# A two-layer macaron transformer on one core: where the last mixings lie, and how three side banks of PSUM are given out

### What is the reference?

```python
x = x + 0.5 * experts(norm(x))        # layer 0: router of 3 matmuls, 8 experts, top 2, capacity 80
x = x + attention0(norm(x))           # 16 heads of 8, causal
x = x + 0.5 * experts(norm(x))
x = x + 0.5 * mixing(norm(x))         # layer 1
x = x + attention1(norm(x))           # 16 heads of 8, block mask
x = x + 0.5 * mixing(norm(x))         # the last mixing

def mixing(x):
    x_prev = shifted_by_one_token(x)
    xr = mu_r * x + (1 - mu_r) * x_prev
    xk = mu_k * x + (1 - mu_k) * x_prev
    return sigmoid(xr @ W_r.T) * (square(relu(xk @ W_k.T)) @ W_v.T)
```

### What was edited?

It has two parts. The last mixings (those after the attention of layer 1) of the batches 0, 1, 2 and 3 (2 and 3 are `BACK + 2` and `BACK + 3` in layer 1) get other places in the line of ticks and, in part, other scratch: that of batch 0 computes in `dispt[1]`, that of batch 1 in `work`, those of batches 2 and 3 in `rh1` and `rh2`. Choice, dispatch and router of stretches m = 5, 6 and 7 begin with the first tick of their stretch. And the three side banks are given to all side steps alike: each new fill takes the bank whose last content was closed first in the order of the plan, and one that is filled in parts stays open until its last part.

```diff
-        xdiff, xk, xr, kact, rtan = ([d[:, i, :] for d in dispt] for i in range(SC))
-        rv = xdiff
+        def scratch(r, s):
+
+            if r == (0, 1):
+                at = dispt[1] if s == 0 else work[:, :].rearrange("p (i t) -> p i t", i=SC)
+            elif r == (BACK + 2, 1):
+                return [rh1[:, i, :] for i in range(NC)] + [rh2[:, 0, :]]
+            else:
+                at = dispt[s]
+            return [at[:, i, :] for i in range(SC)]
...
+        FOREVER = 10 ** 6
...
-            middle = last_tick - 22 if m > 1 else -1
+            middle = {1: -1, 7: last_tick - 20}.get(m, last_tick - 22)
             mixed = m in (3, 5, 6, 7)
-            leading = {5: last_mixing(0, 0, PAIR), 6: last_mixing(0, 1, 1), 7: last_mixing(BACK + 2, 0, PAIR)}.get(m, [])
-            at = first_tick
-            if leading:
-                at = first_tick + (5 if m != 6 else 0)
-                lay(at, at + 4, leading)
-                if m in (5, 6):
-                    ticks[at + 5, 1].append(("fill", BACK + 4 + m - 5))
+            if m == 5:
+                lay(ready(6) + 2, ready(6) + 6, last_mixing(0, 0, PAIR))
+                ticks[ready(6) + 7, 1].append(("fill", BACK + 4))
+                lay(ready(7) + 3, ready(7) + 7, last_mixing(0, 1, PAIR))
+                ticks[ready(7) + 8, 1].append(("fill", BACK + 5))
+            if m == 7:
+                lay(middle + 2, middle + 9, last_mixing(BACK + 2, 0, 0))
+                lay(ready(11) + 2, ready(11) + 8, last_mixing(BACK + 2, 1, 0))
             early = experts_norm(m + 1, 0) if m + 1 < len(EXPERTS_OF) and m != 5 else []
-            start = first_tick if not leading else at + 4
-            lay(start, middle, (choice(m, 0) if m > 1 else []) + dispatch(m, 0) + interleave(turned(m, 0), early))
-            lay(first_tick if m != 6 else at + 7, middle, (experts_norm(m, 1) if m in (1, 6) else []) + router(m, 1))
+            lay(first_tick, middle, (choice(m, 0) if m > 1 else []) + dispatch(m, 0) + interleave(turned(m, 0), early))
+            lay(first_tick, middle, (experts_norm(m, 1) if m in (1, 6) else []) + router(m, 1))
...
-        lay(first_tick, first_tick + 6, last_mixing(BACK + 2, 1, 1))
         for a in range(12, INSTANCES):
-            lay(max(ready(a) + 1, first_tick + 7), min(ready(a) + NH - 1, LAST), last_mixing(batch_of(a) - a % PAIR, a % PAIR, a % PAIR))
+            lay(max(ready(a) + 1, first_tick + 2), min(ready(a) + NH - 1, LAST), last_mixing(batch_of(a) - a % PAIR, a % PAIR, a % PAIR))
...
-        fills = []
+        ROOMS = 3
+        nth, count = {}, [0] * ROOMS
+        closed, at = [-1] * ROOMS, 0
         for _, _, steps in plan:
             for step in steps:
-                if step[0] in FILLS and (step[0] not in PARTS or step[-1] == 0):
-                    fills.append(whole(step))
-        nth, count = {}, [0, 0]
-        for step in fills:
-            if aside(step):
-                nth[step] = 2, count[1]
-                count[1] += 1
-            else:
-                nth[step] = count[0] % 2, count[0] // 2
-                count[0] += 1
+                if step[0] not in FILLS:
+                    continue
+                at += 1
+                if whole(step) not in nth:
+                    i = min(range(ROOMS), key=lambda i: closed[i])
+                    nth[whole(step)] = i, count[i]
+                    count[i] += 1
+                i = nth[whole(step)][0]
+                closed[i] = at if step[0] not in PARTS or step[-1] == PARTS[step[0]] - 1 else FOREVER
...
                     def mixed(r, s):
                         d = mixed_in[r, s]
+                        xdiff, xk, xr, _, _ = scratch(r, s)
+                        if (r, s) == ((0, 1), 1):
+                            dve.wait_ge(*full("dt", 5, 1, SC - 1))
                         dve.wait_ge(*took("turn", d, ("mixing", *r, s)))
```

More of the change, by code:

```diff
@@ L712, in macaron @@
         x_parked = {i: sem(f"x_parked_{i}") for i in PARKED}
-        filled = sem_ring("filled", 3)
-        taken = sem_ring("taken", 3)
+        filled = sem_ring("filled", ROOMS)
+        taken = sem_ring("taken", ROOMS)
         dve_chain = sem("dve_chain")
@@ L993, in mix_keys @@
                         act.wait_ge(*full("ck", r, s))
-                        act.activation(kact[s], bank(room("ck", r, s)), ACT.Relu).then_inc(taken[nth["ck", r, s][0]], 1)
+                        kact = scratch(r, s)[3]
+                        act.activation(kact, bank(room("ck", r, s)), ACT.Relu).then_inc(taken[nth["ck", r, s][0]], 1)
                         act.wait_ge(*took("ck", r, s))
-                        act.activation(kact[s], kact[s], ACT.Square).then_inc(ck_sq[s], 1)
+                        act.activation(kact, kact, ACT.Square).then_inc(ck_sq[s], 1)
                     def mix_gates(r, s):
                         act.wait_ge(*full("cr", r, s))
-                        act.activation(rtan[s], bank(room("cr", r, s)), ACT.Tanh, scale=0.5).then_inc(taken[nth["cr", r, s][0]], 1)
+                        act.activation(scratch(r, s)[4], bank(room("cr", r, s)), ACT.Tanh, scale=0.5).then_inc(taken[nth["cr", r, s][0]], 1)
                     def turned_y(a):
@@ L1201, in mixed @@
                         d = mixed_in[r, s]
+                        xdiff, xk, xr, _, _ = scratch(r, s)
+                        if (r, s) == ((0, 1), 1):
+                            dve.wait_ge(*full("dt", 5, 1, SC - 1))
                         dve.wait_ge(*took("turn", d, ("mixing", *r, s)))
-                        link(dve.tensor_tensor(xdiff[s], xt[d][:, 1:1 + T], xt[d][:, 0:T], ALU.subtract))
-                        for dst, col in ((xk[s], COL_MK), (xr[s], COL_MR)):
-                            dve.scalar_tensor_tensor(dst, xdiff[s], bias[:, col:col + 1], xt[d][:, 0:T],
+                        link(dve.tensor_tensor(xdiff, xt[d][:, 1:1 + T], xt[d][:, 0:T], ALU.subtract))
+                        for dst, col in ((xk, COL_MK), (xr, COL_MR)):
+                            dve.scalar_tensor_tensor(dst, xdiff, bias[:, col:col + 1], xt[d][:, 0:T],
                                                      ALU.mult, ALU.add).then_inc(mix[s], 1)
@@ L1210, in mix_add @@
                         i = r[0] + s
+                        rv, rtan = scratch(r, s)[0], scratch(r, s)[4]
                         dve.wait_ge(*took("cr", r, s))
                         dve.wait_ge(*full("cv", r, s))
-                        dve.scalar_tensor_tensor(rv[s], rtan[s], 1.0, bank(room("cv", r, s)), ALU.add,
+                        dve.scalar_tensor_tensor(rv, rtan, 1.0, bank(room("cv", r, s)), ALU.add,
                                                  ALU.mult).then_inc(taken[nth["cv", r, s][0]], 1)
                         dve.wait_ge(*took("cv", r, s))
-                        last = dve.scalar_tensor_tensor(flat(x_of(i)), rv[s], 0.25, flat(x_of(i)), ALU.mult, ALU.add)
+                        last = dve.scalar_tensor_tensor(flat(x_of(i)), rv, 0.25, flat(x_of(i)), ALU.mult, ALU.add)
                         if r[1]:
@@ L1423, in mix_keys @@
                         pe.wait_ge(mix[s], 2 * mixings_before[r, s] + 1)
-                        by_channels(("ck", r, s), wk_t[:, :], xk[s])
+                        by_channels(("ck", r, s), wk_t[:, :], scratch(r, s)[1])
                     def mix_gates(r, s):
                         pe.wait_ge(mix[s], 2 * mixings_before[r, s] + 2)
-                        by_tokens(("cr", r, s), xr[s], wr_t[:, :])
+                        by_tokens(("cr", r, s), scratch(r, s)[2], wr_t[:, :])
                     def mix_values(r, s):
                         pe.wait_ge(ck_sq[s], mixings_before[r, s] + 1)
-                        by_tokens(("cv", r, s), kact[s], wv_t[:, :])
+                        by_tokens(("cv", r, s), scratch(r, s)[3], wv_t[:, :])
                     def by_query(k, b):
```

### Where does the old version spend its time?

One profiled execution on the slowest core, in us unless ns is written; L12 is line 12 of the kernel. 1 busy time (PEld: TensorE's weight loads), 2 busy tenths in 40 slices (PEclk: granted clock), 3 DMA queues, 4 the chain that ended last, 5 costly groups with the idle time before them and its releaser, 6 DMA issues.

```text
span 1567.3 us, 26204 instructions
## 1 busy us (share of the span) xinstructions
PE 1366.8 (87%) x8584; PEld 816.4 (52%) x8584; DVE 948.5 (61%) x3624; ACT 737.8 (47%) x1555; POOL 485.5 (31%) x1187
## 2 busy tenths in 40 slices
PE   2978799999999999999998899688998899787885
PEld 1456346744585466545764565334764457443332
DVE  5052356566676667765766655845667666878662
ACT  1323135455554554554653554434545345555553
POOL 1011023233434433333432322422333233344331
PEclk9989899999999999999999999899999989888888
DMA  6000100010111011110211010110111101111100
GB/s 201 1 0 11 70 22 16 32 47 36 37 48 62 35 48 41 42 49 32 69 38 55 23 46 28 40 44 17 42 42 38 37 31 42 36 66 59 54 23 7
DMA packets 45067, 65.38 MB, mean 42 GB/s; under 512 B 7123, under 2 KB 33030, under 8 KB 44934
## 3 DMA queue, kind: packets, MB, share of 16 engines
q1 hardware_dynamic: 38390, 57.42, 10.5%
q10 hardware_dynamic: 6544, 6.31, 1.4%
HBM read 47.20 MB, written 15.73 MB: 40 GB/s over the span
## 4 chain that ended last, share of the span: by engine, by line
PE 70%; DVE 16%; ACT 5%; issue 3%; DMA 2%; SPq 1%; POOL 0%; ACTq 0%; POOLq 0%; DVEq 0%
PE ps L1280 65%; DVE ps L1246 5%; ACT rh L933 3%; PE ps L1362 2%; PE ps L1293 1%; DMA krep<-kparts 1%; DVE work L1155 1%; DVE xn L1094 1%; PE ps L1487 1%; DVE stats L1074 1%; DVE qmax L1246 1%; ACT prob L1012 1%; DVE work L1142 1%; DVE mv L1077 1%; DVE dispt L1205 1%
## 5 line engine op out<-in xcount | busy, mean ns | idle before, releaser
L1246 DVE CUSTOM_DVE_ANT_0 ps<-ps,mask 128x512 f32<-128x512 f32 (+3 forms) x1024 | 489.8, 507 | 370.9 <-PE ps L1280 367.8
L1012 ACT ACTIVATE prob<-ps 128x384 f32<-128x384 f32 (+1 forms) x768 | 398.1, 525 | 315.3 <-PE ps L1280 305.0
L892 POOL TENSOR_SCALAR_AFFINE_SELECT prob<-prob 128x128 f32<-128x128 f32 (+1 forms) x768 | 280.1, 369 | 745.2 <-ACT prob L1012 742.6
L1280 PE MATMUL ps<-krep,qrep 96*128 96x512 bf16 (+3 forms) x1024 | 275.0, 310 | 49.0 <-DVE qmax L1246 41.6
L1280 PE MATMUL ps<-qrep,krep 99*128 99x512 bf16 (+3 forms) x1024 | 273.0, 308 | 3.6 <-ACT prob L1012 2.9
L1280 PE MATMUL ps<-rh,rw_sb 128*128 128x512 f32 x600 | 257.7, 601 | 18.2 <-ACT rh L933 17.5
L1280 PEld LDWEIGHTS ps<-krep,qrep 96*128 96x128 bf16 x1024 | 96.8, 100 | 226.0 <-issue 119.0
L1280 PE MATMUL ps<-prob,vaug 128*9 128x512 f32 (+3 forms) x2048 | 163.7, 464 | 0.0
L1246 DVE DVE_READ_ACCUMULATOR2_ANT qmax<- 128x1 f32 x1024 | 143.4, 140 | 0.0
L933 ACT ACTIVATE rh<-ps,bias 128x512 f32<-128x512 f32 x120 | 82.4, 687 | 115.4 <-PE ps L1280 114.7
L1280 PEld LDWEIGHTS ps<-rh,rw_sb 128*128 128x128 f32 x600 | 86.5, 173 | 77.8 <-ACT rh L933 37.1
(11 more groups left out here) (162 smaller groups left out, 1593.6 us busy)
## 6 DMA issues: line engine op xcount, KB each, us to landing
qrep<-qparts SPq DMA_DIRECT2D x192, 96.0 KB
krep<-kparts SPq DMA_DIRECT2D x192, 96.0 KB
qparts<-qparts SPq DMA_DIRECT2D x16, 384.0 KB, 2.5
kparts<-kparts SPq DMA_DIRECT2D x16, 384.0 KB, 2.5
ew_sb<-L_ffn_eW ACTq DMA_DIRECT2D x1, 2048.0 KB, 13.3
x<-L_attn_x SPq DMA_DIRECT2D x8, 256.0 KB, 4.3
out<-x SPq DMA_DIRECT2D x8, 256.0 KB, 4.7
rw_sb<-L_ffn_rW ACTq DMA_DIRECT2D x1, 1024.0 KB, 5.9
```

The costliest lines, as they stand in the source:

```text
L892: pool.affine_select(out=v, in_=v, compare_op=ALU.is_ge, fill=0.0, base=0, pattern=blocks_of + [[1, P]], channel_multiplier=-1).then_inc(c ...
L1012: act.activation(prob[:, k % PRING, PROB_AT[b]:PROB_TO[b]], bank(key_bank(k, b), 0, width(b)), ACT.Exp).then_inc(ex, 1)
L1246: ins = dve.tensor_tensor_reduce(out=v, in0=v, in1=mask[:, T - size:T], scale=1.0, scalar=LOWEST, op0=ALU.add, op1=ALU.max, accum_out=qmax ...
L1280: return pe.matmul(o, left, right, start=start, stop=stop, skip_group_check=True)
```

### How fast was the old version?

| | before |
|---|---|
| median of 3 runs | 1571.63 us (1564.41 to 1572.33) |
| the profiled execution | 1569.17 us, span 1567.3 us |
| PE busy | 1366.8 us (87% of the span) |
| DVE busy | 948.5 us (61%) |
| ACT busy | 737.8 us (47%) |
| GpSimd busy | 485.5 us (31%) |
| mean granted clock of TensorE | 0.952 |

### Faster or slower?

The edit saved 4.7% of the run time.

The changed kernel takes 1492.99 us (median of 4 runs, 1490.06 to 1499.65), the kernel before 1568.53 us beside it. The ratio is 0.9525 with a 95% interval of 0.9481 to 0.9569, 75.5 us less. The prediction had the direction. It said 1546 us with a range of 1525 to 1568 us, so even its lower end is 32 us above the measured time.

The account below looks back on a forecast made before the run. The prediction took PE to set the pace almost everywhere. It summed 17 us from the thin stretches, 9 us from the banks and nothing from the tail to 26 us: 1571.6 to 1546 us, range 1525 to 1568.

Parts of the forecast that it names:

- the banks were priced at 9 us: Router's matmuls: ACT rh holds PE up 30.6 us in 57 waits; three shared banks would save 9 us.
- true waits of the last two chunks: Router's waits for ACT rh: part of the 30.6 us is a true wait and stays; no separate size given.
- time that would come back at the next wait for `qmax`: Router's bank gain: part of the 30.6 us returns at the next qmax wait; no separate size given.
- The prediction's strongest way to the slow side: Shared banks make main-stream fills wait while h2 holds one open; mixings lengthen full ticks of m=5, m=7; 1588 us, slower 0.07.
- The schedule was priced at 17 us: Thin stretches: spreading steps and moving mixings recovers 0.35 of 49 us excess idle and clock cost, 17 us.
- the three thin stretches: 820:875, 985:1060 and 1200:1300 us, starts of experts m=5, 6, 7: 32 us excess idle, about 17 us clock cost.
- The tail was priced at nothing: 1300:1545 us: loses one mixing, but has 43 us idle already and ends in the last heads' chain; gain nothing.
- The fear that fuller ticks would cost: Full ticks of m=5 and m=7: mixings put there lengthen them; part of the 1588 us case, slower 0.07.
- its slow case: The 41.6 us of qmax waits grow by half, thin stretches gain only 5 us: 1588 us; slower 0.07.

### Why was the prediction right in its direction and less than half as large?

**The main cause.** The kernel became 75.5 us faster (1568.5 to 1493.0 us). Sharing the three side banks by which closed first brings 51.3 us of it: put alone into the kernel before, it took 1517.3 us. The new places and scratch of the last mixings bring 23.5 us: alone they took 1545.0 us. The ratios 0.9659 and 0.9862 multiply to 0.9526, and both together measured 0.9525.

**The step that failed: the banks were priced at 9 us.** They measured 51.3 us. The prediction took the 30.6 us in which PE stood idle for ACT's `rh` (the relu that empties the router's bank) as the whole price of the router's single bank, and then discounted it: for true waits of the last two chunks of `rh`, and for time that would come back at the next wait for `qmax`. All three steps of that missed.

- The recorded idle time was no upper bound. The time that the router's matmuls add to PE's line, idle time included, fell by 38.8 us (346.3 to 307.5), of which only 24.4 us was recorded as idle. Two waits looked at closely cost 1.37 us where their records say 0.89 us. Most of the difference, 0.33 us, is that a recorded idle time starts at the recorded end of the last matmul, while with the bank free the next matmul starts 0.16 to 0.17 us ahead of that end. The Trainium skill's page "Perfetto Trace Analysis", section "Tensor Engine Instruction (MATMUL, LD_WEIGHTS)", says that the profiler estimates a matmul's end; this trace agrees in so far as a matmul can start ahead of it. The other 0.15 us goes with the weight load: that of a waiting matmul starts only with the matmul, while with the bank free it starts 0.05 to 0.16 us ahead of it, under the matmul before. The Trainium skill says the same of the free case, in "TensorE: Matmul & The Clock Gate", section "Step-by-step: what each phase is for": the next tile's weights can load while this tile's matmul runs.
- Little was a true wait. With the banks alone the 57 waits for the router's relu in `rh` are gone from PE's waits. In their place 6.5 us in 15 pieces, which the profile puts down to issue, stand at the router's matmuls, and each piece ends 0.10 us behind the end of a relu into `rh`, which these matmuls read: those are the true waits. The others came from the same bank being filled again at once, 63 times in the order of the program, after the rule never.
- Little came back. The wait for `qmax` went from 41.6 to 48.4 us with the banks alone, 6.8 us of it, beside 48.9 us of span saved.

**What was left out: the main stream.** The prediction looked at the router only. With the banks alone the experts' matmuls gained 10.0 us as well (160.1 to 150.1). None of their banks had been filled again at once before; most of them came up again at the second fill, and with the new rule at the third. Of the 15.6 us that went ahead of the first head, 4.7 us are such time of the experts and 9.6 us are the router's, both of them part of the 10.0 and 38.8 us. With the new rule only for the steps ahead of the ticks the kernel took 1557.7 us, 10.9 us less, with the first head 9.6 us earlier.

**Most of it is that no bank is filled again at once, in either stream.** With the router alone free to choose, its waits were gone (307.6 us) and the time was still 1566.0 us, a ratio of 0.9981: the router's second layer (`h2`, which fills a bank in four parts) held one of the main stream's two banks open, 40 main fills went into the other one right behind each other, and the experts' matmuls grew to 184.5 us. When those fills could use the third bank, and nothing else was changed, the kernel took 1530.6 us, 36.1 us less than before. The prediction's strongest way to the slow side, fills of the main stream that wait while `h2` holds a bank open, is thus real, and the rule with three banks for all avoids it. The third bank for the main stream everywhere brings the rest: 13.4 us between the medians of that kernel and of the banks alone, with 10.2 us in the experts' matmuls. Given to the main stream alone it was worth little: the experts' matmuls fell to 150.1 us, the router's grew to 356.2 us in its shared bank, and the kernel took 1563.1 us.

**The schedule was priced at 17 us and measured 23.5 us.** The prediction let the three thin stretches, where the experts of m = 5, 6 and 7 begin, give back 17 us. In sum that was nearly right: with the schedule alone heads 112 to 208 took 13.8 us less, and PE's idle time there fell from 68.7 to 59.2 us. But the three did not share in it. Heads 144 to 176, which lost a mixing, went from 194.6 to 174.6 us (idle time 24.0 to 11.9), and the parts on both sides of them, which took in one each, grew by 3.2 and 3.0 us. The tail was priced at nothing because it is idle for 43 us anyway. It gained 9.6 us with its idle time unchanged: it lost a mixing's matmuls, and its granted clock went from 0.85 to 0.89. Its idle time did not absorb the work that left. How the 9.6 us divide between the work and the clock was not separated.

**The fear that fuller ticks would cost** was partly right: with the schedule alone heads 112 to 121 went from 46.9 to 63.1 us and heads 187 to 208 from 109.1 to 126.9 us. But the waits for `qmax`, which the prediction let grow by half for its slow case, stayed at 41.9 us (41.6 before), and the rest of the line gave back more.

### What carries over to other kernels?

Price a wait for a PSUM bank by the time between the starts of the matmuls on either side of it, against a pair that did not wait, and not by the idle time in the table of waits; for the pair looked at here the one was 1.5 times the other. Before giving a stream a bank of its own, count in the order of the program how often a bank is opened by the very next fill after it closed, for every stream, with banks that are held open through several parts in the count. Here 63 such cases went with 57 waits, and 40 of them in the other stream took back nearly all that the router had gained. A count of none is not the end of it: the experts still gained 10 us when their banks mostly came up again at the third fill instead of the second. And when one stream may borrow from the other, give the other a way out too, or the wait only moves.

### What did the runs show of the hardware that was not expected?

A wait of a matmul for its output bank costs more than the idle time recorded ahead of it, in two ways. The smaller one is that it holds up its own weight load: at 476.16 us load and matmul start together, after 0.67 us without a load and 0.44 us without a matmul, while without the wait the same load starts 0.22 us ahead of the recorded end of the matmuls before it (453.28 against 453.50 us). The larger one is the recorded end itself: without the wait the matmul starts 0.17 us ahead of it (453.33 us). In the two waits looked at the ends make up 0.33 us and the slower start 0.15 us beside 0.89 us of recorded idle time. That the slower start is due to the held load was not tried by a run of its own, and the split was not summed over all waits; over the whole kernel 30.6 us of such waits were recorded, and the router's share of PE's time fell by 38.8 us when they were gone.
